# Attention 1 of an early-fusion block: key copies, value and output projection moved in the engine queues, value bias moved into the output bias

## Chip, cores and metric

The kernel runs on the 8 cores of one Trainium2 chip. Each core has its own 8 of the 64 sequences, and nothing is exchanged between cores. The metric is the device time of the slowest core in microseconds (us); lower is better.

## What is computed

```python
# per sequence: 16 image tokens + 128 text tokens = 144 tokens of 256 features
h   = concat(patches @ tok_W.T + tok_b + pos_emb, txt)
x   = layernorm(h)
qkv = (x @ qkv_w.T + qkv_b).reshape(144, 16, 48)          # q, k, v of 16 features a head
a   = softmax(q @ k.T * 16**-0.5, -1)                     # attention 1, 16 heads, no mask
h1  = (a @ v) @ fc_w.T + fc_b + x + h                     # fc, with both residuals
# then: layernorm, causal latent attention with rotary keys (attention 2) and residual,
#       then RMS norm, 8 experts of which each token takes 2, and one shared expert
```

The change lies in attention 1 alone (in the kernel's names: A; attention 2 is B, the experts are M).

## The kernel before

Activations lie with features on partitions and the 144 tokens (T) of one sequence in the free dimension; 144 = 128 + 16, and the 16 tokens beyond 128 are the "rem" part. Keys and queries are split in three bf16 parts that sum to the f32 value, written to DRAM and read back as stacks of 96 rows per head, so that a bf16 product gives f32 scores. 16 heads are 4 groups (g) of 4 heads (j), each head in a quadrant of 32 partitions: 16 columns of values and 16 columns of ones, so that one product gives the weighted values and the sum of the weights.

Every engine has one instruction queue in a fixed order, written out by hand in the block at the end of the kernel; semaphores join them. In the main loop of attention 1 (s = 0 to 7) these stages of different sequences are interleaved, with n = s+1, m = s+3, k = s+4:

- **TensorE (PE)**: for each group g of sequence s the transposed scores (`scores_t`, L410, and `scores_t_rem`, L420), and for sequence n the scores (`scores`, L368, `scores_rem`, L377) from which maxima are taken. Between them: values of n (`project_v_rem`, L339, and `project_v`, L346), mean of k (L311), output projection of s-1 (`fc`, L450), weighing of groups 0 and 1 (`weigh` pair 0, L433 and L436), variance of k (`var`, L318), `turn_max` (L389), queries and keys of m (`project_qk` 0 and 1, L330), weighing of groups 2 and 3. "Slot g" below is the stretch with the four score products of group g.
- **ScalarE (ACT)**: `exps` of each group (L592 and L593), first and second bf16 part (L572, L578), `qk_out` (L564), `inv_std` (L555, L557), `out_even` (L525, L526), `max_rows` (L585), logarithm and exponential for 1/sum (`inv_sums`, L598, L600).
- **VectorE (DVE)**: `maxima` (L495, L497), `centre` (L458), `v_out` (L472, L478), `split_max` (L506, L510, L512), `residual` (L548), `out_odd` (L533, L534), `sums` (L541), `spread_max` (L519).
- **GpSimd (POOL)**: `third_part` (L639), `divide` (L645), squares (L615, L621), `add_norm` (L627), `normalise` (L465), `add_tiles` (L609), `rest_one` (L633), `copy_keys_rem` (L489), which copies the 16 last keys of all heads for `scores_t_rem`.

For s = 4 and 5 (b = s-4 = 0 and 1) the statistics of attention 2 take the place of those of k: its `square` and `inv_mean_square` on ACT, and `rms_terms` (L1020, L1022) on DVE. In s = 5 and 6 B's projections stand where `project_qk` stood; B's `rope_raw` follows on ACT in s = 5, and PE waits for it before s = 6. The queues are in order: an instruction that waits holds all behind it on its engine.

Two PSUM banks matter. Bank 7 holds mean, variance and the result of `fc` in turn: `var` of k waits until `residual` of s-1 has read `fc`'s result (`need(pe, sem["h1"], n - FIRST - 1)`). Bank 6 holds values and turned maxima of a sequence.

## Time and profile before

| | us |
|---|---|
| median of 3 runs (lowest, highest) | 421.72 (421.26, 423.32) |
| the profiled execution, its own time | 418.99 |
| its span on the slowest core | 417.2 |
| spans of the 8 cores | 415.2 to 417.2 |
| attention 1's loop, s = 0 to 7 | 105.37 (from 47.21 to 152.58) |

Busy shares of the span on the slowest core are 87% for PE, 58% for DVE, 54% for ACT, 39% for POOL. The profile shows one execution; times in it count from the span's start, and "L450" is line 450 of the kernel. A timeline row gives start, duration, engine, line, operation, tiles, how many instructions the row merges, and in brackets how long the engine sat idle before it and which instruction ended that. An f32 product shows as two PE instructions. A busy row of DVE or POOL can hold a wait for a port.

### The profile page before, as it was taken

What the parts mean: (1) busy time and instruction counts of PE and PEld (TensorE: products, weight loads), DVE (VectorE), ACT (ScalarE), POOL (GpSimd) and SP (SyncE); (2) the same over time, 40 slices, a digit from 0 to 9 for tenths busy, and PEclk for the clock granted to TensorE, in tenths of its full rate; (3) what the DMA queues carried; (4) which work ended last, traced back from release to release, by engine and by line L of the source; (5) the groups of instructions that cost most, each with busy time, mean ns of one, the idle gap of its engine ahead of it and who ended that gap; (6) DMA issues with size and microseconds to landing.
All of it is one profiled execution on the core that took longest, in us unless ns stands there. A gap on an engine that the chain in (4) does not pass through costs nothing.

```text
span 417.2 us, 9937 instructions; the slowest of 8 cores (415.2 to 417.2 us)
## 1 busy us (share of the span) xinstructions
PE 362.3 (87%) x3776; PEld 310.0 (74%) x3776; DVE 243.3 (58%) x679; ACT 226.2 (54%) x513; POOL 163.9 (39%) x193
## 2 busy tenths in 40 slices
PE   4477589888898788999999899998799999999996
PEld 4465467676675567878787778776678989998996
DVE  5163679888888828456575757563642443544433
ACT  1154166768756645567676767676554453343331
POOL 2255345565433516251715242433402633442331
PEclk9596599999999789999999999999989999999999
DMA  7968855644550222434333332313000000100101
GB/s 174 302 145 175 159 165 131 134 109 89 111 133 0 51 66 61 97 108 121 78 120 81 113 85 70 90 26 96 19 2 2 2 0 2 38 2 0 39 1 38
DMA packets 22527, 33.73 MB, mean 81 GB/s; under 512 B 5916, under 2 KB 14012, under 8 KB 22480
## 3 DMA queue, kind: packets, MB, share of 16 engines
q1 hardware_dynamic: 20896, 31.84, 30.0%
q0 software_dynamic: 864, 0.85, 1.6%
q8 instruction: 30, 0.49, 0.5%
q10 hardware_dynamic: 720, 0.41, 0.5%
q14 instruction: 17, 0.14, 0.1%
HBM read 18.54 MB, written 5.90 MB: 59 GB/s over the span
## 4 chain that ended last, share of the span: by engine, by line
PE 41%; issue 17%; DVE 14%; ACT 12%; POOL 12%; DMA 2%; ACTq 0%; POOLq 0%; DVEq 0%
PE psum L1433 10%; PE psum L1458 5%; PE psum L996 3%; DMA e_pos<-in_pos 2%; POOL b_roped_lo L1221 2%; PE psum L450 2%; ACT b_stack_b L1160 2%; PE psum L330 2%; DVE m_up L1476 1%; POOL a_rest L633 1%; POOL b_x L1210 1%; PE psum L875 1%; PE psum L968 1%; POOL a_part L639 1%; ACT b_rz L1191 1%
## 5 line engine op out<-in xcount | busy, mean ns | idle before, releaser
L1433 PE MATMUL psum<-m_xn,m_up 128*128 128x384 f32 x324 | 61.5, 339 | 0.0
L1433 PEld LDWEIGHTS psum<-m_xn,m_up 128*128 128x128 f32 x324 | 56.2, 188 | 0.9 <-issue 0.6
L1629 POOL TENSOR_TENSOR m_hidden<-m_hidden,m_hidden 128x384 fp32r<-128x384 f32 x26 | 26.9, 1034 | 57.8 <-ACT m_hidden L1608 57.8
L1608 ACT ACTIVATE m_hidden<-m_hidden 128x384 fp32r<-128x384 f32 x26 | 13.6, 525 | 46.8 <-DVE m_hidden L1544 41.0
L1541 DVE TENSOR_TENSOR m_gated<-psum,m_silu 128x384 f32<-128x384 f32 x23 | 12.8, 558 | 40.2 <-PE psum L1433 25.8
L1215 POOL TENSOR_TENSOR b_with_cos<-b_raw,b_rope_cos 128x720 f32<-128x720 f32 x8 | 13.7, 1714 | 56.2 <-ACT b_raw L1142 56.2
L1458 PE MATMUL psum<-m_hidden,m_down 128*128 128x384 f32 x156 | 31.2, 336 | 0.0
L592 ACT ACTIVATE a_prob<-psum 128x576 f32<-128x576 f32 x32 | 20.8, 649 | 14.6 <-PE psum L420 14.2
L330 PE MATMUL psum<-a_xn,a_wqk 128*128 128x144 f32 x128 | 22.9, 336 | 5.4 <-DVE a_xn L465 3.1
L1458 PEld LDWEIGHTS psum<-m_hidden,m_down 128*128 128x128 f32 x156 | 27.5, 188 | 0.0
L495 DVE TENSOR_REDUCE a_nmax<-psum 128x4 f32<-128x576 f32 x32 | 24.1, 754 | 3.7 <-PE psum L377 3.1
L330 PEld LDWEIGHTS psum<-a_xn,a_wqk 128*128 128x128 f32 x128 | 20.1, 225 | 7.0 <-issue 4.6
L1232 POOL TENSOR_TENSOR b_ot<-b_ouz,b_rz 128x576 f32<-128x576 f32 x8 | 14.7, 1843 | 26.1 <-ACT b_rz L1193 26.1
L1176 ACT ACTIVATE b_prob<-psum 128x512 f32<-128x512 f32 x32 | 18.9, 591 | 9.2 <-PE psum L944 9.2
L1069 DVE TENSOR_REDUCE b_nmax<-psum 128x4 f32<-128x512 f32 x32 | 21.2, 681 | 2.2 <-PE psum L904 2.1
L875 PE MATMUL psum<-b_xr,b_wq_rope 128*128 128x144 f32 x128 | 17.8, 292 | 2.6 <-DVE b_xr L1031 2.1
L633 POOL TENSOR_TENSOR a_rest<-a_qk,a_part 128x288 f32<-128x288 f32 x16 | 11.8, 738 | 20.8 <-ACT a_part L572 20.8
L1160 ACT ACTIVATE b_stack_b<-b_stacks 128x512 bf16<-128x512 f32 x32 | 18.2, 616 | 2.2 <-DMA b_stacks<-b_roped_lo 2.2
L939 PE MATMUL psum<-b_stacks,b_roped_hi 128*128 128x512 f32 x32 | 19.3, 603 | 0.0
L875 PEld LDWEIGHTS psum<-b_xr,b_wq_rope 128*128 128x128 f32 x128 | 16.1, 190 | 3.9 <-DVE b_xr L1031 3.2
L858 PE MATMUL psum<-b_xr,b_wq_nope 128*128 128x144 f32 x128 | 17.5, 290 | 1.2 <-ACT a_probrem L593 0.8
L1601 ACT ACTIVATE m_silu<-psum 128x384 f32<-128x384 f32 x27 | 13.1, 486 | 9.9 <-PE psum L1433 9.8
(249 smaller groups left out, 1002.0 us busy)
## 6 DMA issues: line engine op xcount, KB each, us to landing
a_stacks<-a_spill SPq DMA_DIRECT2D x48, 144.0 KB, 3.8
a_spill<-a_part SPq DMA_DIRECT2D x32, 144.0 KB, 2.8
b_stacks<-b_nope SPq DMA_DIRECT2D x64, 72.0 KB, 2.0
b_stacks<-b_roped_hi SPq DMA_DIRECT2D x32, 72.0 KB, 2.0
b_stacks<-b_roped_lo SPq DMA_DIRECT2D x32, 72.0 KB, 2.1
...
```

The costliest lines, as they stand in the source:

```text
L330: mm = pe.matmul(ps[:, qk_bank(n, which), t * T:(t + 1) * T], wqk[:, k, 2 * which + t, :], xn[n % STAGES][:, k, :], start=(k == 0), stop=( ...
L495: dve.tensor_reduce(nmax[:, 0, HPG * g:HPG * g + HPG].rearrange("p (b j) -> p b j", b=2), two_heads(b).rearrange("p b (j k) -> p b j k", j ...
L592: act.activation(prob[g % 2][:].rearrange("p (b j) q -> p b (j q)", b=2), two_heads(b), ACT.Exp, scale=HD1 ** -0.5)
L858: mm = pe.matmul(ps[:, first_bank(n) + g // 2, (g % 2) * T:(g % 2 + 1) * T], wq_nope[:, k, g, :], xr[:, k, :], start=(k == 0), stop=(k == ...
L875: mm = pe.matmul(ps[:, first_bank(n) + g // 3, (g % 3) * T:(g % 3 + 1) * T], w, xr[:, k, :], start=(k == 0), stop=(k == DT - 1))
L939: pe.matmul(b, roped_hi[p][:, GROUPS, 0:P], q, start=False, stop=False)
L1069: dve.tensor_reduce(nmax[:, HPG * G:HPG * G + HPG], ps[:, G % 2, :].rearrange("p (m k) -> p m k", m=HPG), AX.X, ALU.max, negate=True).then ...
L1160: act.activation(stack_b[:, own, :], places(p)[:, own, 0:P].bitcast(F32), ACT.Copy).then_inc(sem["cast"], 1)
L1176: act.activation(prob_of(s, G)[:], ps[:, 4 + G % 2, :].rearrange("p (m q) -> p m q", m=HPG), ACT.Exp, scale=0.125).then_inc(sem["exp"], 1)
L1433: mm = pe.matmul(gu[b][w][:, 0:width], up_parts[a][:, i, k, w, :], xn_parts[p][x][:, k, :], start=(j == 0 and k == 0), stop=(j == 2 and k ...
L1458: mm = pe.matmul(y[t][:, 0:width], down_parts[a][:, i, t * P:(t + 1) * P], hidden_parts[b][x][:], start=(i == 0 and j == 0), stop=(i == AL ...
L1629: pool.tensor_tensor(hidden_parts[b][1][:], hidden[b][:], hidden_parts[b][0][:].bitcast(F32), ALU.subtract).then_inc(sem["lo"], 1)
```

## The change

- **Order.** POOL: `copy_keys_rem` of n stands ahead of `rest_one` of m. PE: `project_v` of n moves from slot 0 to behind slot 1; `fc` of s-1 from behind slot 1 to behind slot 2 and `turn_max`; `var` of k from behind slot 2 to behind the projection that follows. DVE: `maxima` 1 goes ahead of `v_out`; `residual` of s-1 goes behind `maxima` 2 and `spread_max` 0 and 1; `maxima` 3 goes ahead of B's `rms_terms`. ACT: `max_rows` 0 and `qk_out` 0 go ahead of `inv_std`; B's `inv_mean_square` goes behind `exps` 3.
- **Bias.** The weights of a row sum to one, so the value bias passes through the attention unchanged: `project_bias` multiplies it once by the output weights, and `add_bias` adds the result to `fc_b`. The bias load shrinks from 128x256 to 128x2.
- **Values.** `v_out` is one copy of 128x256 and one product of 128x256 with the quadrant mask, instead of two additions of 128x128 and four of 16x64. For that `xn` is padded with zeros to 160 columns, and the tiles of values have 144 columns a group; for odd groups the window starts 16 columns earlier.
- `out_even` of pair 0 also waits for `divide` of s-1.

```diff
-    bv = sb("a_bv", [P, D])
+    bv = sb("a_bv", [P, PAIRS])
-    xn = [sb(f"a_xn{i}", [P, DT, T]) for i in range(STAGES)]
+    xn = [sb(f"a_xn{i}", [P, DT, PAD_T]) for i in range(STAGES)]
     nmax_rem = sb("a_nmax_rem", [P, GROUPS])
...
         return stacks[s % STAGES][:].rearrange("r (w j g c) -> r j w g c", j=HPG, w=2, g=GROUPS)
...
+    def v_of(p, g, j):
+
+        at = v_first(g) + Q * j
+        return v_main[p][:].rearrange("p g c -> p (g c)")[:, at:at + Q]
+
     def v_place(p, g):
-        at = g % 2 * P
-        return v_rem[p][:, g // 2, at:at + P]
+        at = v_first(g)
+        return v_rem[p][:].rearrange("p g c -> p (g c)")[:, at:at + P]
+
+    def values_of(tile):
+
+        return tile[:, :, 0:P].rearrange("p g (j e) -> p g j e", e=Q)[:, :, :, 0:HD1]
     S_BANK, ST_BANK, OUT_BANK = (4, 0, 2, 4), (0, 2, 0, 2), (4, 5, 2, 3)
...
         need(pe, sem["nt"], PAIRS * n)
         for j in heads:
             for k in range(DT):
-                pe.matmul(ps[Q * j:Q * j + REM, MAX_BANK, D:D + GROUPS * HD1], xn[n % STAGES][:, k, P:T],
+                pe.matmul(ps[Q * j:Q * j + Q, MAX_BANK, D:D + GROUPS * HD1], xn[n % STAGES][:, k, P:PAD_T],
                           wv[:, k, :].rearrange("p (g j d) -> p g j d", g=GROUPS, j=HPG)[:, :, j, :],
                           start=(k == 0), stop=(k == DT - 1))
...
         for g in own:
             for j in heads:
-                mm = pe.matmul(ps[Q * j:Q * j + Q, OUT_BANK[g], 0:T], v_main[p][:, HPG * g + j, :], prob[g % 2][:, j, :],
+                mm = pe.matmul(ps[Q * j:Q * j + Q, OUT_BANK[g], 0:T], v_of(p, g, j), prob[g % 2][:, j, :],
                                start=False, stop=True)
...
     def v_out(dve, n, q):
         dve.wait_ge(sem["v"], n + 1)
-        by_pair = "p (a o j d) -> p a o j d"
-        for o in range(2):
-            dve.tensor_tensor(
-                v_main[q][:].rearrange("p (a o j) d -> p a o j d", a=PAIRS, o=2)[:, :, o, :, o * HD1:(o + 1) * HD1],
-                ps[:, MAX_BANK, 0:D].rearrange(by_pair, a=PAIRS, o=2, j=HPG)[:, :, o],
-                bv[:].rearrange(by_pair, a=PAIRS, o=2, j=HPG)[:, :, o], ALU.add)
-        for j in heads:
-            r = slice(Q * j, Q * j + REM)
-            last = dve.tensor_tensor(
-                v_rem[q][r].rearrange("p a (o c) -> p a o c", o=2)[:, :, :, Q * j:Q * j + HD1],
-                ps[r, MAX_BANK, D:D + GROUPS * HD1].rearrange("p (a o d) -> p a o d", a=PAIRS, o=2),
-                bv[r, :].rearrange("p (a o j d) -> p a o j d", a=PAIRS, o=2, j=HPG)[:, :, :, j, :], ALU.add)
-        last.then_inc(sem["vout"], 1)
+        if n == 0:
+            dve.wait_ge(sem["tables"], TABLES)
+        dve.tensor_copy(values_of(v_main[q]), ps[:, MAX_BANK, 0:D].rearrange("p (g j d) -> p g j d", g=GROUPS, j=HPG))
+        dve.tensor_tensor(values_of(v_rem[q]),
+                          spread(ps[:, MAX_BANK, D:D + GROUPS * HD1].rearrange("p (g d) -> p g d", g=GROUPS), 2, HPG),
+                          spread(spread(quadrant[:], 1, GROUPS), 3, HD1), ALU.mult).then_inc(sem["vout"], 1)
+
+    def project_bias(pe):
+
+        for t in range(DT):
+            for i in range(PAIRS):
+                mm = pe.matmul(ps[:, STAT_BANK, t:t + 1], fcw[:, i, t * P:(t + 1) * P], bv[:, i:i + 1],
+                               start=(i == 0), stop=(i == PAIRS - 1))
+        mm.then_inc(sem["const"], 1)
+
+    def add_bias(dve):
+
+        dve.wait_ge(sem["const"], CONST + 1)
+        dve.tensor_tensor(fcb[:], fcb[:], ps[:, STAT_BANK, 0:DT], ALU.add).then_inc(sem["const"], 1)
...
     def out_even(act, s, i):
         act.wait_ge(sem["pv"], GROUPS * s + 2 * i + 1)
+        if i == 0:
+            need(act, sem["ot"], s)
         b = ps[:, OUT_BANK[2 * i], 0:T]
         act.activation(ou[:, i, :], b, ACT.Copy, scale=half[:, 0:1])
         act.activation(den[:, i, :], b, ACT.Copy, scale=half[:, 1:2]).then_inc(sem["ou_even"], 1)
...
+        if s == 0:
+            dve.wait_ge(sem["const"], CONST + 2)
...
         for i in range(2):
             dve.memset(v_main[i][:], 1.0)
             dve.memset(v_rem[i][:], 0.0)
+        for i in range(STAGES):
+            dve.memset(xn[i][:, :, T:PAD_T], 0.0)
         dve.memset(nmax_parts[:], 0.0)
         dve.memset(keys_rem[0:SPLIT * HD1], 0.0).then_inc(sem["const"], 1)
         dve.wait_ge(sem["const"], 1)
         for i in range(2):
             for j in heads:
                 for o in range(2):
-                    at = o * P + Q * j
-                    last = dve.memset(v_rem[i][Q * j:Q * j + REM, :, at:at + Q], 1.0)
+                    at = Q * j + (P if o else HD1)
+                    span = v_rem[i][Q * j:Q * j + REM].rearrange("p (a o) c -> p a (o c)", o=2)[:, :, at:at + HD1]
+                    last = dve.memset(span, 1.0)
         last.then_inc(sem["const"], 1)
...
-    f["bv"] = np.broadcast_to(b[:, 2].reshape(1, D), (P, D))
+    f["bv"] = b[:, 2].reshape(PAIRS, 2, HPG, HD1).transpose(2, 1, 3, 0).reshape(P, PAIRS)
...
+                pe.wait_ge(a_sem["lnv"], 4)
+                A.project_bias(pe)
                 A.turn_max(pe, 0, 1)
...
                     if n < seqs:
                         A.scores_rem(pe, n, 0)
                         A.project_v_rem(pe, n)
-                        A.project_v(pe, n)
                     else:
                         B.project_v(pe, 0)
+                    if s == 0:
+                        pe.wait_ge(a_sem["const"], A.CONST + 2)
                     if k < seqs:
                         A.mean(pe, k)
                     elif b < 2:
...
                     A.scores_t_rem(pe, s, 1)
                     if n < seqs:
                         A.scores_rem(pe, n, 1)
+                        A.project_v(pe, n)
+                    if s == last:
+                        pe.wait_ge(b_sem["vout"], 1)
+                    A.weigh(pe, s, p, 0)
+                    A.scores_t(pe, s, 2)
+                    if n < seqs:
+                        A.scores(pe, n, 2)
+                    A.scores_t_rem(pe, s, 2)
+                    if n < seqs:
+                        A.scores_rem(pe, n, 2)
+                        A.turn_max(pe, n, 0)
                     if s > 0 and k < seqs:
                         A.fc(pe, s - 1, a_sem["xc"], k + 1)
                     elif s > 0:
                         A.fc(pe, s - 1, b_sem["xc"] if b < 2 else b_sem["nb"], min(b + 1, 2))
-                    if s == last:
-                        pe.wait_ge(b_sem["vout"], 1)
-                    A.weigh(pe, s, p, 0)
-                    A.scores_t(pe, s, 2)
-                    if n < seqs:
-                        A.scores(pe, n, 2)
-                    A.scores_t_rem(pe, s, 2)
-                    if n < seqs:
-                        A.scores_rem(pe, n, 2)
-                    if k < seqs:
-                        A.var(pe, k)
-                    elif b < 2:
-                        B.var(pe, b)
-                    if n < seqs:
-                        A.turn_max(pe, n, 0)
                     if m < seqs:
                         A.project_qk(pe, m, 0)
                     elif m == seqs:
...
                         B.project_rope(pe, 0)
                     elif n == last:
                         B.project_nope(pe, 0)
+                    if k < seqs:
+                        A.var(pe, k)
+                    elif b < 2:
+                        B.var(pe, b)
                     A.scores_t(pe, s, 3)
                     if n < seqs:
                         A.scores(pe, n, 3)
...
                 A.split_max(dve, 0, 1)
+                A.add_bias(dve)
...
                     if n < seqs:
+                        A.maxima(dve, n, 1)
                         A.v_out(dve, n, 1 - p)
-                        A.maxima(dve, n, 1)
                         A.split_max(dve, n, 0)
                     else:
                         B.v_out(dve, 0, 0)
                     if n == last:
                         B.turn(dve, 0)
+                    A.out_odd(dve, s, 0)
+                    A.sums(dve, s, 0)
+                    if n < seqs:
+                        A.maxima(dve, n, 2)
+                        A.spread_max(dve, n, 0)
+                        A.spread_max(dve, n, 1)
                     if s > 0:
                         A.residual(dve, s - 1, 1 - p)
-                    A.out_odd(dve, s, 0)
-                    A.sums(dve, s, 0)
-                    if n < seqs:
-                        A.maxima(dve, n, 2)
+                    if n < seqs:
+                        A.maxima(dve, n, 3)
                     if 0 <= b < 2:
                         if b == 0:
                             dve.wait_ge(b_sem["weights"], B.WEIGHTS)
                         B.rms_terms(dve, b)
                     if n < seqs:
-                        A.spread_max(dve, n, 0)
-                        A.spread_max(dve, n, 1)
-                        A.maxima(dve, n, 3)
                         A.split_max(dve, n, 1)
                     if b == 0:
                         B.rms_norm(dve, 0)
...
                     A.out_even(act, s, 0)
                     A.exps(act, s, 2)
+                    if n < seqs:
+                        A.max_rows(act, n, 0)
+                    if m < seqs:
+                        A.qk_out(act, m, 0)
                     if k < seqs:
                         A.inv_std(act, k)
                     elif b < 2:
                         B.inv_std(act, b)
-                    if n < seqs:
-                        A.max_rows(act, n, 0)
+                    A.exps(act, s, 3)
                     if 0 <= b < 2:
                         B.inv_mean_square(act, b)
-                    if m < seqs:
-                        A.qk_out(act, m, 0)
-                    A.exps(act, s, 3)
                     if m < seqs:
                         A.first_part(act, m, 0)
                         A.qk_out(act, m, 1)
...
+                    if n < seqs:
+                        A.copy_keys_rem(pool, n)
                     if m < seqs:
                         A.rest_one(pool, m, 0)
                         A.rest_one(pool, m, 1)
-                    if n < seqs:
-                        A.copy_keys_rem(pool, n)
```

## Rows read from the trace of the kernel before

**Rows 1.** Windows of the loop, s = 0, 2, 4, 5, 6, 7: us, busy and count per engine, clock, DMA, GB/s

```profile
47.21:61.29 14.08, 12.65 (x151) 10.00 (x149) 9.65 (x30) 7.23 (x21) 3.93 (x6) 0.81 0.76 168
...
74.16:87.03 12.87, 11.33 (x159) 9.20 (x158) 11.26 (x37) 9.19 (x27) 7.24 (x11) 1.00 0.55 117
...
99.90:113.63 13.73, 11.55 (x158) 9.25 (x158) 12.31 (x42) 10.13 (x30) 6.60 (x11) 1.00 0.47 110
113.63:127.80 14.17, 11.84 (x162) 9.69 (x162) 10.61 (x39) 9.02 (x26) 4.89 (x8) 1.00 0.46 106
127.80:141.67 13.87, 11.00 (x155) 8.58 (x154) 12.80 (x41) 8.21 (x23) 7.12 (x6) 0.99 0.01 1
141.67:152.58 10.91, 8.73 (x84) 6.76 (x85) 4.16 (x18) 5.74 (x16) 2.71 (x3) 0.70 0.44 110
```

**Rows 2.** Timeline of PE in s = 2

```profile
75.34 0.25 PE L420 MATMUL psum<-a_stacks,a_keys_rem 128*32 128x144 bf16 x4 [0.52 <-POOL a_keys_rem L489]
...
78.53 1.25 PE L450 MATMUL psum<-a_ot,a_fcw 128*128 128x144 f32 x8 [0.57 <-POOL a_ot L645]
79.61 0.65 PE L433 MATMUL psum<-a_probrem,a_vrem 128*128 128x144 f32 x4
...
81.67 0.51 PE L318 MATMUL psum<-a_sqs,ones_avg 128*128 128x144 f32 x2
...
82.71 1.22 PE L330 MATMUL psum<-a_xn,a_wqk 128*128 128x144 f32 x8 [0.46 <-ACT a_probrem L593]
83.76 0.41 PE L410 MATMUL psum<-a_stacks 128*128 128x144 bf16 x4
...
84.60 1.25 PE L330 MATMUL psum<-a_xn,a_wqk 128*128 128x144 f32 x8
```

**Rows 3.** Timeline of ACT, end of s = 2 and start of s = 3

```profile
85.88 0.65 ACT L564 ACTIVATE a_qk<-psum,a_bqk 128x144 f32<-128x144 f32 x2
...
86.92 0.36 ACT L525 ACTIVATE a_ou<-psum,a_half 128x144 f32<-128x144 f32 x1
...
88.51 0.65 ACT L592 ACTIVATE a_prob<-psum 128x576 f32<-128x576 f32 x1 [0.32 <-PE psum L420]
```

**Rows 4.** Timeline of DVE, end of s = 2 and s = 3

```profile
87.58 0.37 DVE L533 SCALAR_TENSOR_TENSOR a_den<-psum,a_half,a_den 128x144 f32<-128x144 f32 x1 [0.71 <-ACT a_den L526]
...
88.62 0.62 DVE L519 COPY a_stacks<-a_nt 32x576 bf16<-32x576 bf16 x2
...
90.27 0.46 DVE L458 TENSOR_TENSOR a_xc<-h,psum 128x288 f32<-128x288 f32 x1
90.65 0.48 DVE L472 TENSOR_TENSOR a_v<-psum,a_bv 128x128 f32<-128x128 f32 x2
91.05 0.91 DVE L478 TENSOR_TENSOR a_vrem<-psum,a_bv 16x64 f32<-16x64 f32 x4
...
93.50 0.64 DVE L548 SCALAR_TENSOR_TENSOR h<-psum,a_fcb,a_res 128x144 f32<-128x144 f32 x2
...
95.18 0.74 DVE L495 TENSOR_REDUCE a_nmax<-psum 128x4 f32<-128x576 f32 x1
```

**Rows 5.** Timeline of PE in s = 0

```profile
49.05 2.08 PE L346 MATMUL psum<-a_wv,a_xn 128*128 128x256 f32 x4
...
53.80 0.73 PE L433 MATMUL psum<-a_probrem,a_vrem 128*128 128x144 f32 x4 [0.97 <-ACT a_probrem L593]
```

**Rows 6.** Timeline of DVE, B's terms in s = 4

```profile
109.03 0.30 DVE L1020 TENSOR_TENSOR b_norm_a<-b_rstd,psum 128x144 f32<-128x144 f32 x1
```

**Rows 7.** Timeline of ACT in s = 4

```profile
110.00 0.41 ACT L1123 ACTIVATE b_ln_rms<-b_norm_b,eps 128x144 f32<-128x144 f32 x1 [0.77 <-DVE b_norm_b L1022]
...
110.80 0.65 ACT L564 ACTIVATE a_qk<-psum,a_bqk 128x144 f32<-128x144 f32 x2
```

**Rows 8.** Timeline of DVE ahead of the loop

```profile
40.98 1.99 DVE L506 TENSOR_TENSOR a_nmax<-a_nmax_rem,a_quadrant 128x8 f32<-128x8 f32 x1
```

**Rows 9.** Timeline of POOL in the same stretch

```profile
42.16 0.78 POOL L627 TENSOR_TENSOR a_res<-h,a_xn 128x288 f32<-128x288 f32 x1
```

More of the change, by code:

```diff
@@ L179, in attention1 @@
     spill = [nc.dram_tensor(f"a_spill{i}", [PARTS + 1, P, GROUPS * T], BF16).ap() for i in range(2)]
-    v_main = [sb(f"a_v{i}", [P, HEADS, Q]) for i in range(2)]
-    v_rem = [sb(f"a_vrem{i}", [P, PAIRS, 2 * (P + HD1)]) for i in range(2)]
+    v_main = [sb(f"a_v{i}", [P, GROUPS, P + HD1]) for i in range(2)]
+    v_rem = [sb(f"a_vrem{i}", [P, GROUPS, P + HD1]) for i in range(2)]
     nmax = sb("a_nmax", [P, 2, HEADS])
@@ L676, in attention1 @@
         out_even, out_odd, sums, residual, max_rows, inv_std)
-    stage.square = square
+    stage.square, stage.project_bias, stage.add_bias = square, project_bias, add_bias
     stage.copy_keys_rem, stage.spread_max = copy_keys_rem, spread_max
@@ L2115, in _ @@
                         B.turn(dve, 0)
-                    if s > 0:
-                        A.residual(dve, s - 1, 1 - p)
                     A.out_odd(dve, s, 0)
@@ L2121, in _ @@
                         A.maxima(dve, n, 2)
+                        A.spread_max(dve, n, 0)
+                        A.spread_max(dve, n, 1)
+                    if s > 0:
+                        A.residual(dve, s - 1, 1 - p)
+                    if n < seqs:
+                        A.maxima(dve, n, 3)
                     if 0 <= b < 2:
```

16 lines of the change are left out of this document (9 added, 7 removed).

## Prediction, written before the change was run

> **What bounds the kernel now.** I read the page first: the chain that ended last crosses every stage once, so time taken out of attention 1's loop comes off the end. Then the windows of the loop, one per sequence [rows 1]: s = 1 to 3 take 12.87 us each (one of the three stands there), s = 0 takes 14.08, s = 4 to 7 take 13.73, 14.17, 13.87 and 10.91; the sum is 105.37. PE is busy 11.33 of 12.87 and DVE 11.26: neither is full, both are close, so the period is set by waits that go round. PE's timeline shows them [rows 2]: 0.52 for the key copy, 0.57 for `divide` ahead of `fc`, 0.46 for `exps` 2 ahead of `project_qk` 0. The chain goes round through all three: `fc`, `weigh`, slot 2, `exps` 2, `project_qk`, slot 3, `qk_out`, `first_part`, `rest_one`, the key copy, `exps` 0, `second_part`, `third_part`, `divide`, `fc`. The change cuts it twice: the key copy no longer stands behind `rest_one`, and `weigh` no longer behind `fc`. So the old loop goes; the question is which loop is next.
>
> **The parts, in a steady iteration (s = 1 to 3).** Let the iteration start at 0.
>
> *Key copy.* It can run when slot 3 is done, some 3 us before slot 0 needs it. The 0.52 wait goes.
>
> *v_out.* Two additions and four small ones now take 91.99 - 90.65 = 1.34 us of DVE, where 91.99 is 91.05 + 0.94, the four with the gap to the next [rows 4]. The new pair has no row. From below: 128 columns start to start take (91.05 - 90.65)/2 = 0.20, so no less than 0.40 for both. From above: the 288-column subtraction lasts 0.46, so 0.92 for both. I take 0.70, as 256 is nearest 288 and successive instructions overlap (90.27 to 90.65 is 0.38 for that subtraction). DVE gains 0.6.
>
> *fc behind slot 2, var behind project_qk.* PE reaches `var` 0.84 + 0.10 + 1.08 + 1.05 us after slot 2 begins: 81.67 less 0.84 is where slot 2 began in s = 2, `fc` is 79.61 - 78.53 = 1.08, `project_qk` 83.76 - 82.71 = 1.05 [rows 2]. But `var` needs `residual` of s-1 (bank 7), and that now stands behind `out_odd`, `sums`, `maxima` 2 and two `spread_max` on DVE. Behind the waiting `var` on PE stand slot 3, `project_qk` 1, `weigh` pair 1 and the next slot 0; for them wait `exps` 3, `qk_out` 1 and `out_odd` 1. That makes a loop of DVE, all of it from rows. From `out_odd` 1 (87.58) to the two `spread_max` 88.62 - 87.58 = 1.04; these and `maxima` 0 take 90.27 - 88.62 = 1.65; `centre` 90.65 - 90.27 = 0.38 [rows 4]; new `v_out` 0.70; `maxima` 1 and `split_max` 93.50 - 91.99 = 1.51; `out_odd` 0 with `sums` and `residual` 95.18 - 93.50 = 1.68; `maxima` 2 and two spreads again 1.65. That is 8.61, and `residual` is done. Then 0.05 to PE, `var` 82.71 less the 0.46 wait, less 0.10 for `turn_max`, less 81.67 is 0.48, of which 0.35 is `var` itself and the rest the way from ACT; slot 3 84.60 - 83.76 = 0.84 [rows 2]; from `project_qk` 1 to `qk_out` 85.88 - 84.60 = 1.28, to `out_even` 86.92 - 85.88 = 1.04 [rows 3], to `out_odd` 1 87.58 - 86.92 = 0.66. Sum 12.83, less 0.1 that `out_odd` still waited inside the 1.68: **12.7 us, against 12.87**. PE would wait about 0.7 at `var`. With `v_out` at 0.40 the loop is 12.4, at 0.92 it is 12.9. Three iterations: -0.5 (from -1.4 to +0.1).
>
> *s = 0.* There is no `fc` here. `project_v` took 2.08 at a clock of 0.81 and stood ahead of slot 1, so `weigh` waited 0.97 for `exps` 1 until 53.80 [rows 1, 5]. With it behind slot 1, `exps` 1 starts 1.9 earlier, and `weigh` follows `project_v` at about 52.6: -1.2. `var` now stands ahead of slot 3 where PE used to have slack: +0.35. Together -0.9.
>
> *s = 4.* Two things of attention 2. `exps` 1 waits for B's `square`, and that for `centre` on DVE, which starts 90.27 - 87.03 = 3.24 us into an iteration [rows 1, 4], after the change as before. With `centre` 0.46, `square` 0.35, `exps` 0.65 and some 0.3 for its rem part and the way to PE [rows 3, 4], `weigh` begins at 5.0. Slot 3 begins at 5.0 + 1.22 (`weigh`, 80.83 - 79.61) + 0.84 + 0.10 + 1.08 + 1.05 + 0.7 (the wait for `residual`) + 0.35 = 10.3; in a steady iteration it begins 3.3 (next sentences) before the end of 12.7, at 9.4. That is +0.9. And ACT's `inv_mean_square`, now behind `exps` 3, waits for `rms_terms`, now behind `maxima` 3, which needs slot 3. From slot 3's start: scores 0.92, `maxima` 1.00, terms 0.65 (two of 0.30 and the gap) [rows 6], then logarithm and exponential 110.80 - 110.00 = 0.80 [rows 7]: `first_part` 0 starts 3.45 after slot 3, not 1.6. Behind it wait `qk_out` 1 (+0.35 +0.65) and on that the next iteration's `scores_t` 0 (bank 0): it starts 4.55 after slot 3, where a steady one starts 87.03 - 83.76 = 3.27 [rows 1, 2]: +1.3. 12.7 + 0.9 + 1.3 is 14.9 against 13.73 [rows 1]: **+1.2**.
>
> *s = 5.* The same wait on ACT now holds `rope_raw`, and PE waits for that ahead of s = 6: 3.45, 0.85 for its two copies (each as long as a `qk_out` of that width) and 0.1 to PE are 4.4 after slot 3. `weigh` begins at 5.4, as `out_odd` 1 of s = 4 was late by some 0.4; B's projection has 20 PE instructions, `project_qk` 8 in 1.05, so 2.6, in which `residual` gets done. Slot 3 begins at 5.4 + 1.22 + 0.84 + 0.10 + 1.08 + 2.6 + 0.35 = 11.5 or 11.6. 15.9 against 14.17: **+1.7**.
>
> *s = 6 and 7.* No statistics. `weigh` no longer follows `fc`; in s = 6 it can begin about 1 us earlier, but slot 3's maxima then wait for `residual` and the spreads beside POOL's long products: -0.4. In s = 7 `fc` waited for `divide` ahead of `weigh`; without that -0.5.
>
> *The rest.* The bias product (8 small PE instructions) and `add_bias` lie in PE's wait for `split_max` ahead of the loop; three more clears on DVE lie in its wait for the first load. If that cover were gone they would cost some 1.1 (as much as `fc`'s 8) and 0.3 once. The smaller bias load may bring the first loads forward: between 0 and -0.5, I take -0.1, as the load that the start waits for was issued ahead of it.
>
> *Sum.* -0.9 -0.5 +1.2 +1.7 -0.4 -0.5 -0.1 = **+0.5 us**. On the profiled execution's own time, 418.99, that is 419.5; the runs' median lies 2.7 above that execution, so it is 422.3 there.
>
> **The rivals.**
>
> *A. DVE does not bind (faster).* If `v_out` costs 0.40 and the overlap of DVE's instructions is better than the start-to-start gaps say, `residual` is in time for `var`. Then ACT's path (`exps` 0, parts, `inv_sums`, `exps` 1, `weigh`) sets a period of about 12.2, s = 4 and 5 lose 0.5 each less, and the start gives its 0.5: -0.67 x 3 - 0.9 + 0.7 + 1.2 - 0.9 - 0.5 = -2.4, or 419.3. If PE lost all its waits the period would be 11.5 and the time 416. For it: PE's period without its three waits is only 12.87 - 1.55 = 11.3 [rows 2]. Against it: DVE's 11.26 busy in 12.87 [rows 1], with `residual` last in a long row.
>
> *B. The split maxima lose the port to POOL (slower).* After the change `split_max` 1 falls where POOL has `normalise`, `add_tiles`, the key copy and two `rest_one` in one row, 3.1 us without a gap. [rows 8] show what that can do: one addition of 128x8, 0.17 elsewhere, took 1.99 and ended at 42.97, as POOL's last product before a gap ended (42.16 + 0.78 = 42.94) [rows 9]. `turn_max` 1 has 0.6 us of slack; beyond that each us is lost. At 1.0 per iteration in s = 1 to 4 the time is 426. Against it: that is the only addition of the 16 which took so long, and a short gap lets DVE in.
>
> The Trainium skill, page "SBUF — State Buffer", section "Who interferes with whom", says the same of the mechanism: a DVE instruction with two SBUF inputs contends with a GpSimd one that reads SBUF, and whoever holds the shared pair holds it for its whole instruction. By that rule alone a wait would end with one POOL instruction, 0.8 at most, and B would cost 0.2 per iteration; the row of 1.99 shows more.
>
> *C. The statistics of attention 2 cost more (slower).* If the late spreads and `rms_norm` push `out_odd` 1 in s = 4 and 5 and then B's first rotation, each loses another 1.2: 424.7. For it: these two iterations have DVE at 12.31 and 10.61 busy and ACT waiting for DVE already (0.77) [rows 1, 7]. Against it: my two windows already count these waits once.
>
> **How the numbers follow.** The forecast, the old loop traded for DVE's, has 0.42 and its own range 420 to 424; A 0.26, B 0.14, C 0.18. The likeliest gives 422.3. A change within 0.5% (419.6 to 423.8) is about what measurement cannot tell from none. Faster by over 0.5%: most of A and a little of the forecast, 0.25; slower: B, most of C, 0.32; the rest 0.43. The range takes in A down to 417.5 and C and most of B up to 425.8.
>
> **What the profile would show.** Right: no wait of PE for the key copy or for `divide`; a wait at `var` of about 0.7 for `residual`; `v_out` at 0.70; steady windows of 12.7, s = 4 at 14.9 and s = 5 at 15.9, with ACT idle 1 us ahead of L1123's successor. Wrong: steady windows under 12.3 (A), an L506, L510 or L512 of over 1 us in each iteration (B), or windows of s = 4 and 5 like before, which would bring the time to 419.4.

## Result and the profile after

The changed kernel takes 423.74 us against 421.12 for the one before, medians of 12 runs each beside one another; the ratio is **1.0070, interval 1.0048 to 1.0092**. It is slower by 0.7%: 2.6 us between the medians, 2.9 by the ratio, which leaves out the few executions of either kernel in which a die ran at a lower clock. The forecast was 422.3 in a range of 417.5 to 425.8: the range holds the time, but the likeliest case was "within 0.5%", and the ratio lies outside it. (The forecast counted from 421.72 for the kernel before, which came out at 421.12 beside the changed one; by the time alone, 423.74 is just inside its 423.8.)

The loop holds the whole difference. These are windows of it after, s = 0, 2, 4, 5 and 7, on core 7, by the start of the first `scores_t` of each sequence, in the columns of [rows 1]:

```profile
47.94:62.36 14.42, 12.65 (x150) 9.95 (x149) 9.86 (x27) 7.89 (x23) 5.06 (x9) 0.82 0.88 197
...
75.76:89.15 13.39, 11.56 (x158) 9.08 (x158) 11.11 (x34) 9.15 (x26) 7.16 (x12) 1.00 0.45 112
...
102.55:116.43 13.88, 11.64 (x158) 9.12 (x158) 10.48 (x37) 8.99 (x26) 5.64 (x9) 1.00 0.43 106
116.43:132.01 15.58, 13.31 (x161) 10.71 (x161) 10.53 (x37) 9.36 (x27) 4.82 (x8) 0.89 0.40 96
...
145.45:157.54 12.09, 10.12 (x84) 7.33 (x85) 4.01 (x18) 5.38 (x15) 2.71 (x3) 0.58 0.37 94
```

One core's s = 7 swings by over 1 us with its granted clock (0.58 here), so I compare the median of the eight cores in each window from here on:

| us | s=0 | 1 to 3, each | 4 | 5 | 6 | 7 | sum |
|---|---|---|---|---|---|---|---|
| before | 14.04 | 12.87 | 13.74 | 14.17 | 13.87 | 11.86 | 105.87 |
| after | 14.46 | 13.40 | 13.88 | 15.59 | 13.46 | 11.69 | 109.44 |
| difference | +0.4 | +1.6 (three) | +0.1 | +1.4 | -0.4 | -0.2 | +3.6 |
| forecast | -0.9 | -0.5 (three) | +1.2 | +1.7 | -0.4 | -0.5 | +0.6 |

(The last column is the median of the cores' sums, not the sum of the medians; added up, the differences are +3.0.)

Two more windows depend on the granted clock of TensorE, and a median hides it. In s = 0 the cores of the kernel before take from 13.07 (clock 0.88) to 15.53 (0.69). In s = 5 every core of the kernel before has 1.00, but only core 4 of the changed one: it takes 15.36, six cores at 0.89 take 15.58 to 15.65, and core 0 at 0.80 takes 17.13. So 1.2 of the +1.4 is there at the full clock, and the rest is clock. PE on core 7: ahead of the fall it had sat idle for 0.93 and for 0.66, and behind it the clock is at the lower of its two levels, 1.2 GHz of 2.4; a product of 0.41 takes 0.69.

```profile
116.43 0.41 PE L423 MATMUL psum<-a_stacks 128*128 128x144 bf16 x4 [0.93 <-ACT a_qk L587]
...
118.00 0.68 PE L352 MATMUL psum<-a_wv,a_xn 128*32 128x64 f32 x16 [0.66 <-ACT a_nt L608]
...
119.25 0.69 PE L423 MATMUL psum<-a_stacks 128*128 128x144 bf16 x4
```

Core 4 has the same two waits and keeps its clock, so the waits alone do not decide whether it falls.

PE now waits 0.94 + 0.67 + 0.22 = 1.83 in a steady iteration, where it waited 1.55 before [rows 2]; the other 0.25 of the longer period is busy time of PE, 11.56 against 11.33. Its waits over s = 1 to 3 (total, times, longest):

```profile
PE psum L402 <- DVE a_nmax_parts L531: 2.9, 3, 1.0
PE psum L331 <- DVE h L571: 2.0, 3, 0.7
PE psum L446 <- DVE a_nmax_rem L516: 0.7, 3, 0.2
```

The waits for the key copy and for `divide` of [rows 2] are gone. (The third row stands ahead of `weigh` and names `maxima`, but `weigh` needs only `maxima` 0, done 1.4 earlier. It starts 0.15 after `exps` 1 ends at 79.33, so that is what it waits for.) `var` (now L331) waits 0.67 for `residual`, as forecast. The wait that was not in the forecast stands at the end of each iteration: `turn_max` 1 (L402) for the second `split_max` (L525, L529, L531), 0.94 to 0.98. PE in s = 2:

```profile
84.59 0.48 PE L331 MATMUL psum<-a_sqs,ones_avg 128*128 128x144 f32 x2 [0.67 <-DVE h L571]
84.91 0.41 PE L423 MATMUL psum<-a_stacks 128*128 128x144 bf16 x4
...
87.41 0.70 PE L449 MATMUL psum<-a_prob,a_v 128*32 128x144 f32 x16
89.05 0.23 PE L402 MATMUL psum<-ident,a_nmax_parts 128*128 128x128 bf16 x1 [0.94 <-DVE a_nmax_parts L531]
...
89.15 0.41 PE L423 MATMUL psum<-a_stacks 128*128 128x144 bf16 x4
```

DVE in the same iteration has `v_out` (L485, L486), the first `split_max`, and the second:

```profile
79.35 0.41 DVE L485 COPY a_v<-psum 128x256 f32<-128x256 f32 x1
79.69 0.41 DVE L486 TENSOR_TENSOR a_vrem<-psum,a_quadrant 128x256 f32<-128x256 f32 x1
80.02 0.15 DVE L525 TENSOR_TENSOR a_nmax<-a_nmax_rem,a_quadrant 128x8 f32<-128x8 f32 x1
80.21 0.50 DVE L529 CAST a_nmax_parts<-a_nmax 128x16 bf16<-128x16 f32 x1
80.74 0.18 DVE L531 TENSOR_TENSOR a_nmax_parts<-a_nmax,a_nmax_parts 128x16 bf16<-128x16 f32 x1
81.34 0.37 DVE L554 SCALAR_TENSOR_TENSOR a_den<-psum,a_half,a_den 128x144 f32<-128x144 f32 x1 [0.42 <-ACT a_den L547]
...
83.80 0.64 DVE L571 SCALAR_TENSOR_TENSOR h<-psum,a_fcb,a_res 128x144 f32<-128x144 f32 x2
85.87 0.76 DVE L514 TENSOR_REDUCE a_nmax<-psum 128x4 f32<-128x576 f32 x1 [1.43 <-PE psum L390]
...
86.87 0.32 DVE L525 TENSOR_TENSOR a_nmax<-a_nmax_rem,a_quadrant 128x8 f32<-128x8 f32 x1
87.22 1.01 DVE L529 CAST a_nmax_parts<-a_nmax 128x16 bf16<-128x16 f32 x1
88.26 0.73 DVE L531 TENSOR_TENSOR a_nmax_parts<-a_nmax,a_nmax_parts 128x16 bf16<-128x16 f32 x1
88.92 0.35 DVE L554 SCALAR_TENSOR_TENSOR a_den<-psum,a_half,a_den 128x144 f32<-128x144 f32 x1
```

`v_out` takes 80.02 - 79.35 = 0.67; 0.70 was forecast. Each instruction of the second split is a tile of 8 or 16 columns. From 86.87 to 88.99 they take 2.12. The cast of the first split, 0.50 at 80.21, is held as well, beside a POOL addition (L644). POOL at both times:

```profile
80.19 0.49 POOL L644 TENSOR_TENSOR a_sqs<-a_sq 128x144 f32<-128x144 f32 x1
...
85.92 0.80 POOL L478 TENSOR_TENSOR a_xn<-a_xc,a_rstd 128x288 f32<-128x288 f32 x1 [0.54 <-ACT a_rstd L580]
86.68 0.49 POOL L632 TENSOR_TENSOR a_xs<-h 128x144 f32<-128x144 f32 x1
87.11 0.39 POOL L508 COPY a_keys_rem<-a_stacks 96x256 bf16<-96x256 bf16 x1
87.47 1.49 POOL L656 TENSOR_TENSOR a_rest<-a_qk,a_part 128x288 f32<-128x288 f32 x2
89.11 0.73 POOL L662 TENSOR_TENSOR a_part<-a_rest,a_part 128x288 bf16<-128x288 f32 x1
```

The row of POOL has no gap from 85.92 to 88.96, and each DVE instruction ends near the end of one of POOL's: 87.19 beside 87.17 (`add_tiles`), 88.23 where the first `rest_one` gives way to the second (87.47 + 1.49/2 = 88.2), 88.99 beside 88.96. In s = 4 POOL is idle from 114.27 to 115.83, and the same three instructions take their plain time:

```profile
114.53 0.16 DVE L525 TENSOR_TENSOR a_nmax<-a_nmax_rem,a_quadrant 128x8 f32<-128x8 f32 x1
114.73 0.17 DVE L529 CAST a_nmax_parts<-a_nmax 128x16 bf16<-128x16 f32 x1
114.94 0.18 DVE L531 TENSOR_TENSOR a_nmax_parts<-a_nmax,a_nmax_parts 128x16 bf16<-128x16 f32 x1
```

That is rival B, to which I had given 0.14. The Trainium skill, page "SBUF — State Buffer", section "Who interferes with whom", says that a DVE instruction with two SBUF inputs, or a copy or cast in one of its two-port modes, contends with GpSimd (POOL), and that the side that comes second blocks until the first one's instruction is over. The ends above agree; but the cast of 1.01 lasted past the end of one POOL instruction (0.39, at 87.50) and into the next, so a wait is not bounded by one instruction of 0.8, which is how I had priced the rule.

### The profile page after: what moved, and what is told of

Its sections match the earlier page's. It is cut to its first block, busy times and chain, and to the rows that moved or that the text cites. A ratio compares the mean times of both kernels' runs of the same rounds, so it can differ in the third digit from the quotient of the medians.

```text
span 422.0 us, 9932 instructions; the slowest of 8 cores (417.1 to 422.0 us)
## 1 busy us (share of the span) xinstructions
PE 367.2 (87%) x3784; PEld 312.0 (74%) x3784; DVE 240.2 (57%) x651; ACT 226.0 (54%) x513; POOL 163.6 (39%) x193
## 4 chain that ended last, share of the span: by engine, by line
PE 43%; DVE 24%; ACT 11%; issue 11%; POOL 5%; DMA 3%; SPq 2%; ACTq 0%; DVEq 0%; POOLq 0%
PE psum L1459 10%; PE psum L1484 5%; DVE a_nmax L514 4%; PE psum L1022 3%; DMA e_pos<-in_pos 2%; SPq L830 2%; PE psum L343 2%; POOL b_roped_lo L1247 2%; ACT b_stack_b L1186 2%; DVE a_stacks L538 2%; PE psum L423 1%; PE psum L446 1%; DVE m_up L1502 1%; DVE a_nmax_rem L516 1%; PE psum L449 1%
## 5 line engine op out<-in xcount | busy, mean ns | idle before, releaser
L1567 DVE TENSOR_TENSOR m_gated<-psum,m_silu 128x384 f32<-128x384 f32 x23 | 12.8, 558 | 40.2 <-PE psum L1459 25.8
L615 ACT ACTIVATE a_prob<-psum 128x576 f32<-128x576 f32 x32 | 20.7, 648 | 13.2 <-PE psum L433 12.9
L587 ACT ACTIVATE a_qk<-psum,a_bqk 128x144 f32<-128x144 f32 x32 | 10.4, 377 | 16.2 <-PE psum L343 16.1
L927 PE MATMUL psum<-b_masks,ident 128*128 128x512 bf16 x32 | 12.3, 383 | 7.2 <-ACT b_stack_b L1186 5.4
L1627 ACT ACTIVATE m_silu<-psum 128x384 f32<-128x384 f32 x27 | 13.2, 488 | 9.9 <-PE psum L1459 9.8
```

Source lines behind the costliest of these rows:

```text
L615: act.activation(prob[g % 2][:].rearrange("p (b j) q -> p b (j q)", b=2), two_heads(b), ACT.Exp, scale=HD1 ** -0.5)
```

## Experiments

Windows are medians of the 8 cores as above; ratios are to the kernel before, beside it on the same chip. Unless said otherwise an edit is made to the kernel after.

**1. The parts of the change by themselves.** The values and the bias in the old order (e1), the new order with the old values and bias (e2), the key copy alone (e3), and e1 with the key copy (e4):

```diff
 # e3 and e4, POOL (e1 and e2 take one half of the diff above)
-                    if m < seqs:
-                        A.rest_one(pool, m, 0)
-                        A.rest_one(pool, m, 1)
                     if n < seqs:
                         A.copy_keys_rem(pool, n)
+                    if m < seqs:
+                        A.rest_one(pool, m, 0)
+                        A.rest_one(pool, m, 1)
```

> The kernel before with the new values and the folded bias, all queues in the old order. Theory: DVE gains 0.65 us per iteration, but the old loop of waits (fc, weigh, project_qk, rest_one, key copy, exps 0, divide) does not pass through v_out, so the steady period stays 12.87 and the ratio to before is 1.000 (0.998 to 1.002). Rival (DVE sets the old period too): period 12.2, ratio 0.992.

> The new order of all queues with the old values (two and four additions) and the old bias. Theory (the new order hands the loop to DVE, which is held by the port in split_max 1): v_out's 1.34 instead of 0.69 adds 0.2 to 0.65 per iteration, as out_odd 0 had 0.42 us of slack: steady period 13.6 to 14.0, ratio 1.011 to 1.015. Rival (the port wait alone decides, at a fixed place): period 13.4 as in the changed kernel, ratio 1.007.

> The kernel before with one edit: copy_keys_rem ahead of the two rest_one on POOL. Theory: PE's wait of 0.52 for the key copy goes and the rest of the old loop moves up by about 0.4: period 12.4 to 12.5, ratio 0.995. Rival (the wait comes back at once at fc, which needs divide behind third_part): period 12.87, ratio 1.000.

> New values and bias with the old order but for copy_keys_rem ahead of rest_one. Theory: as the key copy alone, with DVE out of the way: period 12.3, ratio 0.993 to 0.996. Rival: the same as the key copy alone (0.995), if v_out lies on no loop; 0.988 if both gains add up.

| | median us | ratio (interval) | s=0 | 1 to 3 | 4 | 5 | 6 | 7 |
|---|---|---|---|---|---|---|---|---|
| e1 values, bias | 421.79 | 0.9993 (0.9965, 1.0022) | 13.56 | 12.87 | 13.73 | 14.17 | 13.37 | 12.34 |
| e2 order | 426.41 | 1.0090 (1.0061, 1.0118) | 14.55 | 13.40 | 13.88 | 15.74 | 14.21 | 11.82 |
| e3 key copy | 419.63 | 0.9951 (0.9922, 0.9980) | 13.77 | 12.58 | 13.43 | 13.90 | 13.89 | 11.11 |
| e4 both | 419.59 | 0.9934 (0.9900, 0.9968) | 14.01 | 12.58 | 13.45 | 13.90 | 13.37 | 11.56 |

The order carries the whole loss. The values change no steady window, in the old order or the new one (12.87 and 12.87; 13.40 and 13.40): `v_out` lies on neither loop. For e2 that is a miss: 13.6 to 14.0 was expected, as `v_out` is 0.67 longer there and the slack behind it 0.42. But the first split comes later there, no longer beside the POOL addition of 80.19, and its cast takes 0.17 instead of 0.50. So DVE is only 0.34 later, and the slack covers that. In e2, on core 4:

```profile
81.01 0.17 DVE L510 CAST a_nmax_parts<-a_nmax 128x16 bf16<-128x16 f32 x1
```

What the values give is 0.5 in s = 6 (13.37 beside 13.87, 13.37 beside 13.89, and 13.44 beside 13.97 on cores at the full clock; the 14.21 of e2 is a median at 0.92), where DVE is the fullest engine [rows 1]. In s = 0 the pairs don't agree (13.56 beside 14.04, but 14.01 beside 13.77); they differ in clock. The key copy alone gives some 0.3 in each of s = 1 to 5, but for s = 2 in e3, where half of the cores took 12.8 to 12.9. It was expected to give 0.4 to 0.5, and e4, at 12.58 and not at 12.3, went by its rival. The other moves then lose 0.82 in each steady window (13.40 against 12.58).

**2. A quiet POOL (e5).** The row beside the second split is broken up: sums of tiles ahead of `add_norm`, the key copy behind it, and then POOL waits until the split is done. `normalise` and attention 2's norm move behind `rest_one`.

```diff
-                    if n < seqs:
-                        A.add_norm(pool, n, 1 - p)
-                    if k < seqs:
-                        A.normalise(pool, k)
                     if k + 1 < seqs:
                         A.add_tiles(pool, k + 1)
                     elif b + 1 < 2:
                         B.add_tiles(pool, b + 1)
-                    if b == 0:
-                        B.layer_norm(pool, 0, 0)
                     if n < seqs:
+                        A.add_norm(pool, n, 1 - p)
                         A.copy_keys_rem(pool, n)
+                        pool.wait_ge(a_sem["nm3"], 2 * n + 2)
                     if m < seqs:
                         A.rest_one(pool, m, 0)
                         A.rest_one(pool, m, 1)
+                    if k < seqs:
+                        A.normalise(pool, k)
+                    if b == 0:
+                        B.layer_norm(pool, 0, 0)
```

> The changed kernel with POOL kept still while split_max 1 runs: add_tiles goes ahead of add_norm, the key copy right behind add_norm, then POOL waits for split_max 1 of n, then rest_one twice and normalise. Theory (POOL's products hold the port from split_max 1): its three instructions take 0.55 instead of 2.06, PE's wait of 0.94 for turn_max 1 goes, the steady period falls from 13.40 to 12.7, and the ratio to before is 0.999 to 1.002. Rival (the three are slow for another reason): period 13.4 or longer, ratio 1.007 to 1.010.

423.79 us, ratio 1.0069 (1.0042, 1.0095). The split is fast (0.17 for L529 and for L531), and PE's wait at L402 falls from 2.9 to 0.3 over three iterations. The steady windows fall to 13.0 only, and s = 4 and 5 rise to 15.23 and 15.86, where PE waits 1.54 and 1.53 for `exps` ahead of `weigh` (core 1, at the full clock). I put that down to `rest_one`, which is now held back and opens the chain to the stacks of a later sequence; no run shows it, and `normalise` was moved as well. The split is shown to be held by POOL; the ratio of 0.999 to 1.002 that was expected did not come, as the cure eats its gain.

**3. `residual` ahead of the two spreads (e6), B's terms ahead of `maxima` 3 (e7).**

```diff
 # e6, DVE
                         A.maxima(dve, n, 2)
-                        A.spread_max(dve, n, 0)
-                        A.spread_max(dve, n, 1)
                     if s > 0:
                         A.residual(dve, s - 1, 1 - p)
                     if n < seqs:
+                        A.spread_max(dve, n, 0)
+                        A.spread_max(dve, n, 1)
                         A.maxima(dve, n, 3)
 # e7, DVE
-                    if n < seqs:
-                        A.maxima(dve, n, 3)
                     if 0 <= b < 2:
...
                         B.rms_terms(dve, b)
                     if n < seqs:
+                        A.maxima(dve, n, 3)
                         A.split_max(dve, n, 1)
```

> The changed kernel with residual of s-1 ahead of spread_max 0 and 1. Theory: fc is done by then, residual ends 0.56 earlier, PE's wait of 0.67 at var falls to 0.1, and the period falls by 0.5 to 12.9, unless POOL's row of products moves up with it and holds split_max 1 as long: ratio 1.001 to 1.003. Rival (var's wait is not on the loop): 13.4 and 1.007.

> The changed kernel with rms_terms ahead of maxima 3 again, for s = 4 and 5 alone. Theory: ACT's inv_mean_square can start 1.0 earlier, the windows of s = 4 and 5 fall by up to 1.0 each (13.88 and 15.58 on the changed kernel), steady ones stay 13.40: ratio 1.002 to 1.004. Rival (rms_terms waits for inv_std anyway and delays maxima 3): no gain, ratio 1.007.

e6: 420.86, ratio 1.0026 (0.9998, 1.0054); steady 12.72, and `var` no longer waits, while the wait at L402 stays at 2.8. e7: 422.30, ratio 1.0051 (1.0033, 1.0069); s = 5 falls from 15.59 to 14.84, s = 4 from 13.88 to 13.69 (up to 1.0 was expected in each), the steady windows stay at 13.40. Of the 0.75 in s = 5, 0.52 is there at the full clock (15.36 to 14.84); the rest is that seven cores of e7 keep it. So the new loop has two waits in series, `var` and `turn_max` 1, and taking either out by itself gives 0.7 (the second in e9).

**4. All three (e8).** e5, e6 and e7 in one kernel.

> The changed kernel with all three: POOL still during split_max 1, residual ahead of the spreads, rms_terms ahead of maxima 3. Theory: the period falls to 12.2 to 12.3, s = 4 and 5 lose 1 to 2 more: ratio 0.988 to 0.992, faster than both kernels. Rival (the next loop, ACT's, is at 12.6): ratio 0.996.

420.71, ratio 1.0012 (0.9989, 1.0035), where 0.988 to 0.992 was expected. Steady windows of 12.3, but s = 5 takes 17.33. Of that, 1.5 is clock. Every core waits 2.2 or 2.3 there for `exps`; cores 1 and 2 keep 1.00 and take 15.78, five at 0.90 take 17.29 to 17.34, and core 3 at 0.82 takes 18.59. On core 0 `fc` runs at the lower level behind that wait, 2.24 long instead of 1.23:

```profile
116.56 0.73 PE L446 MATMUL psum<-a_probrem,a_vrem 128*128 128x144 f32 x4 [2.26 <-ACT a_probrem L616]
...
119.33 2.24 PE L463 MATMUL psum<-a_ot,a_fcw 128*128 128x144 f32 x8
```

So holding POOL by hand costs twice: by the wait, and by the clock that six of the eight cores lose behind it.

**5. One POOL addition moved (e9).** Only `add_tiles`, 128x144 (in s = 3 and 4 that of attention 2), goes ahead of `add_norm`, where POOL is idle (3.91 ahead of it).

```diff
-                    if n < seqs:
-                        A.add_norm(pool, n, 1 - p)
-                    if k < seqs:
-                        A.normalise(pool, k)
                     if k + 1 < seqs:
                         A.add_tiles(pool, k + 1)
                     elif b + 1 < 2:
                         B.add_tiles(pool, b + 1)
+                    if n < seqs:
+                        A.add_norm(pool, n, 1 - p)
+                    if k < seqs:
+                        A.normalise(pool, k)
```

> The changed kernel with one edit on POOL: add_tiles of k+1 stands ahead of add_norm, in POOL's idle time, so the row of products beside split_max 1 is 0.5 us shorter and is held by nothing new. Theory (POOL's row holds the port): split_max 1 takes about 1.5 instead of 2.06, the steady period falls by as much, to 12.9 or 13.0, ratio 1.002 to 1.004. Rival (e5's shorter split had another cause, and no port is held): 13.40, ratio 1.007.

420.85, ratio 1.0012 (0.9994, 1.0030), steady 12.7, better than the 12.9 to 13.0 expected. DVE's second split, s = 2, and then POOL beside it:

```profile
85.97 0.20 DVE L525 TENSOR_TENSOR a_nmax<-a_nmax_rem,a_quadrant 128x8 f32<-128x8 f32 x1
86.21 0.69 DVE L529 CAST a_nmax_parts<-a_nmax 128x16 bf16<-128x16 f32 x1
86.93 0.17 DVE L531 TENSOR_TENSOR a_nmax_parts<-a_nmax,a_nmax_parts 128x16 bf16<-128x16 f32 x1
```

```profile
85.76 0.39 POOL L508 COPY a_keys_rem<-a_stacks 96x256 bf16<-96x256 bf16 x1
86.14 0.73 POOL L656 TENSOR_TENSOR a_rest<-a_qk,a_part 128x288 f32<-128x288 f32 x1
87.33 0.73 POOL L656 TENSOR_TENSOR a_rest<-a_qk,a_part 128x288 f32<-128x288 f32 x1 [0.46 <-ACT a_part L595]
```

Without `add_tiles`, POOL comes to a gap at 86.87, and the split is over at 87.10: 1.13 instead of 2.12. PE's wait at L402 is gone from the list of waits, that at `var` (2.0 for three) is as it was. A single move of 0.49 us of work on an engine with time to spare gives back 0.7 an iteration, and 2.4 us in all by the ratios. It is less than the windows of s = 0 to 3 promise (0.8 and 2.1), as s = 4 rises from 13.88 to 14.69; why, stands in the bullet on s = 4 below.

**6. The moved addition, `residual` and the terms together (e10).**

> The changed kernel with add_tiles ahead of add_norm, residual ahead of the spreads and rms_terms ahead of maxima 3, without the hold of e5. Theory: the gains of e6 (0.69 a period) and e7 (0.75 in s = 5) add up, and that of e9 in part: period 12.4 to 12.5, s = 4 at 13.1, s = 5 at 14.7, ratio 0.994 to 0.998. Rival (s = 5 alone eats it): 1.000 to 1.002.

**418.03 us, ratio 0.9929 (0.9903, 0.9954)**, better than both kernels, 0.7% under the one before. Windows 13.40, 12.0 (three), 13.83, 14.84, 13.39, 11.59. PE's waits over s = 1 to 3 are now only these:

```profile
PE psum L352 <- ACT a_nt L608: 0.8, 3, 0.3
PE psum L381 <- DMA a_stacks<-a_spill: 0.2, 1, 0.2
```

More than expected in the steady windows (12.4 to 12.5), less in s = 4 (13.1). So the new order is worth 0.86 of each steady iteration against the kernel before, 0.3 of it by the key copy, once POOL's row and DVE's order are fitted to it. Of the 1.7 that it wins over e4 in the three steady windows it gives back 1.3 in s = 4 and 5 (13.83 and 14.84 against 13.45 and 13.90); no run isolates why. In time it is not to be told from e4 (0.9929 and 0.9934).

**7. Less of the order.** On e4: `project_v` behind slot 1 and `maxima` 1 ahead of `v_out` (e11); `fc` directly behind the first `weigh`, `residual` behind `sums` 0 (e12).

```diff
 # e11, PE (DVE not shown)
                         A.project_v_rem(pe, n)
-                        A.project_v(pe, n)
...
                         A.scores_rem(pe, n, 1)
+                        A.project_v(pe, n)
 # e12, PE (DVE not shown)
+                    A.weigh(pe, s, p, 0)
                     if s > 0 and k < seqs:
                         A.fc(pe, s - 1, a_sem["xc"], k + 1)
...
-                    A.weigh(pe, s, p, 0)
```

> e4 (new values and bias, key copy ahead of rest_one) with project_v of n behind slot 1 and maxima 1 ahead of v_out, fc, var and residual in their old places. Theory: project_v fills PE's wait for divide and moves nothing else: period 12.58 as in e4, ratio 0.993 to 0.995. Rival (the move lets slot 1 and exps 1 start earlier and shortens the loop through divide): period 12.2, ratio 0.990.

> e4 with fc of s-1 directly behind weigh pair 0 instead of ahead of it, residual directly behind sums 0, out_even 0 waiting for divide as in the changed kernel; var stays behind slot 2. Theory: weigh no longer waits for divide, residual is 0.3 late for var, and the period is 12.4: ratio 0.990 to 0.993, the fastest of all. Rival (out_odd and residual bring the change's loop back): period 12.7 or more, ratio 0.996 to 1.000.

e11: 417.49, ratio 0.9934 (0.9908, 0.9960). Steady windows are 12.58 as in e4; s = 0 falls from 14.01 to 12.71, both at a median clock of 0.82, the 1.2 that I had forecast for moving `project_v`, here with nothing behind it to take it back. It is as fast as e10, within the intervals, but e4 has the same ratio: the gain in s = 0 is smaller than they can show. e12: 423.18, ratio 1.0071 (1.0043, 1.0099), steady 13.25 where 12.4 was expected: a miss. The longest of PE's waits in its s = 1 to 3:

```profile
PE psum L446 <- ACT a_probrem L616: 2.9, 3, 1.0
```

PE stands 1.0 ahead of a `weigh` for its `exps`. I read from it that ACT's row sets this loop, but made no further run on it.

## Why the prediction came out as it did

- **The old loop is cut: right.** No wait for the key copy and none for `divide`.
- **`v_out` 0.70: right** (0.67). **`var` waits about 0.7 for `residual`: right** (0.67). **The loop it stands in: not that of the kernel as made.** I had put `v_out` on the loop and a spread of 12.4 to 12.9 on its cost. The rows of after show 0.42 of slack behind the first split (L554 waits at 81.34 for ACT), and e1 and e2 show no change in a steady window. As the rows run, the chain goes over ACT: slot 0, `exps` 0, the parts, `inv_sums`, `exps` 1 (done 79.33), `weigh`, `out_even`, `out_odd` 0, `maxima` 2, the spreads, `residual`, `var`, slot 3, `maxima` 3, the second split, `turn_max` 1. With the split out of the way, the forecast loop is there whole, in e9: `out_odd` 1 waits 0.72 for ACT, DVE then runs without a wait to the end of `residual` at 83.54, `v_out` in it, and 4.29 later comes the next `out_odd` 1.

```profile
75.11 0.37 DVE L554 SCALAR_TENSOR_TENSOR a_den<-psum,a_half,a_den 128x144 f32<-128x144 f32 x1 [0.72 <-ACT a_den L547]
...
82.90 0.64 DVE L571 SCALAR_TENSOR_TENSOR h<-psum,a_fcb,a_res 128x144 f32<-128x144 f32 x2
```

  That is 8.43 + 4.29 = 12.72, and 12.7 was forecast. ACT's path over `weigh` ends beside it (L547 ends at 80.40, `out_odd` 0 starts at 80.44), so these rows do not say what a shorter `v_out` would be worth.
- **The step that failed: "`turn_max` 1 has 0.6 us of slack".** The forecast took the second split of the maxima as one of 0.5 or 0.6 beside a continuous row of POOL, and left what the port takes to a rival at 0.14. The split took 2.12, 1.5 more; 0.6 of that is slack and 0.94 is PE's wait. It is 0.7 in each of s = 1 to 3: 13.40 measured, 12.7 forecast, 12.7 in e9. In the one case that I had for it, [rows 8, 9], I read "only that addition of the 16" as rarity. But the 16 were not draws: POOL was idle when each of the other fifteen began, and that one began inside an unbroken row. The place where the split was to stand after the change was such a row, in each iteration, and I had written down that it was. The count also took the first of the three instructions alone. The cast behind it was already held before the change, 0.67 or 0.68 instead of 0.17 in the second split of s = 0 to 3, each time to the end of a `rest_one`. In s = 2, DVE and POOL:

```profile
85.99 0.67 DVE L510 CAST a_nmax_parts<-a_nmax 128x16 bf16<-128x16 f32 x1
```

```profile
85.89 0.73 POOL L633 TENSOR_TENSOR a_rest<-a_qk,a_part 128x288 f32<-128x288 f32 x1 [1.31 <-ACT a_part L572]
```

- **s = 0: -0.9 forecast, +0.4 measured.** The gain is there at first: slot 3 starts 57.89 - 47.94 = 9.95 into the iteration, against 58.03 - 47.21 = 10.82 before, so 0.87 is won. Then `turn_max` 1 waits 0.98 for the split. PE before and after, from slot 3:

```profile
58.03 0.41 PE L410 MATMUL psum<-a_stacks 128*128 128x144 bf16 x4
...
61.19 0.23 PE L389 MATMUL psum<-ident,a_nmax_parts 128*128 128x128 bf16 x1
```

```profile
57.89 0.41 PE L423 MATMUL psum<-a_stacks 128*128 128x144 bf16 x4
...
62.26 0.23 PE L402 MATMUL psum<-ident,a_nmax_parts 128*128 128x128 bf16 x1 [0.98 <-DVE a_nmax_parts L531]
```

  From slot 3 to `turn_max` 1 are 3.16 before and 4.37 after. The same cause as in the steady iterations, and it ate the whole term: at a clock of 0.81, s = 0 takes 14.1 before, 14.5 or 14.6 after, and 13.2 or 13.3 in e9, close to the forecast.
- **s = 4: +1.2 forecast, +0.1 measured; the same failed step, the other way round.** The window is 13.88, not 14.9. `weigh` begins 106.70 - 102.55 = 4.15 in and not 5.0, so slot 3 begins at 9.58 and not 10.3; the rest of it, from slot 3 to the next slot 0, is 116.43 - 112.13 = 4.30 (4.55 forecast), with the wait of ACT for `rms_terms` where I had put it (`first_part` 0 starts 115.32 - 112.13 = 3.19 after slot 3; the forecast said 3.45, though its terms add up to 3.37):

```profile
114.65 0.41 ACT L1149 ACTIVATE b_ln_rms<-b_norm_b,eps 128x144 f32<-128x144 f32 x1 [0.79 <-DVE b_norm_b L1048]
```

  A steady iteration spends 89.15 - 84.91 = 4.24 on the same stretch, because of the split. What is missing lies at the start: the split at the end of s = 3 holds PE and so the start of the window, while DVE goes straight on behind it, and `centre` starts 104.90 - 102.55 = 2.35 in and not 3.24. In e9, without that hold, `centre` starts 3.15 in, `weigh` 4.95, slot 3 10.38, and the window is 14.69: each within some 0.2 of the forecast.
- **s = 5: +1.7 forecast, +1.4 measured, +1.2 at the full clock.** Slot 3 begins at 127.94 - 116.43 = 11.51 (11.5 forecast), the rest is 4.07 (4.4). The 11.51 holds 0.2 of clock: on core 4, at 1.00, slot 3 begins 11.29 in. The forecast had no clock in it. Moving only the terms back (e7) returns 0.5 here at the full clock.
- **s = 6: -0.4 forecast and measured, from the wrong cause.** I gave it to `weigh` no longer following `fc`. At the full clock the order alone is +0.1 there (e2, 13.97), the values alone -0.5 (e1, 13.37), and as much in the new order (13.97 to 13.44). **s = 7: -0.5 forecast, -0.2 measured**, within what the clock moves it.
- **Start of the loop.** On the mean of the cores it starts 0.3 later than before, not 0.1 earlier. No run isolates this.

In sum the loss beyond the forecast is one step, the hold of the second split, and it reached from s = 0 to s = 4: e9 takes 0.8 less in s = 0, 2.1 less in s = 1 to 3 and 0.8 more in s = 4, and 2.4 us less in all by the ratios. What is left of the loss in e9, 1.0012, is the +0.5 us of the forecast; the interval there also allows none. That the time of the changed kernel lay in the range is owed to the width given for rival B, which at 0.14 was the least likely case, and not to the likeliest one; it was luck, too, that the hold shortened s = 4 by 0.8.
